# Rounding the last layer's two int8 weights inside the second and third attention of a four-layer transformer

## The edit

- Second attention: 32 blocks of 128 x 512 of both weights in natural layout are loaded by ScalarE's DMA queue, one in each slot, and VectorE takes the row maxima (`RowMaxima`).
- Third attention: 32 blocks of 128 x 512 in turned layout are loaded, multiplied by a row of inverse scales on GpSimd, rounded on VectorE and stored to HBM as bf16, at most one in a slot (`RowRounding`). Five times TensorE turns a broadcast of inverse scales into that row through a transpose bank. GpSimd's order of weight splits has these multiplications at fixed places. The staging ring of turned values goes from four places to two in the second and third attention.
- Fourth attention: all work on W2's rows goes.
- Last feed-forward: all work on W1's rows goes; both rounded weights are loaded from HBM. The first products of rounded weights move ahead (`INT_BEHIND`). Rounding is an addition and a subtraction without clip; of the 16 hidden tiles six instead of two are rounded on VectorE alone, ten instead of eleven on VectorE and ScalarE, none instead of three on GpSimd. The bias row is added ahead of the tile loop, the products of large columns ahead of the rounding, and two of the four last additions are GpSimd's.

The core of the diff (the rest adapts addresses, semaphore counts and the numbering of the transpose banks, and removes the last uses of what went):

```diff
@@ -529,6 +538,130 @@
         }
 
 
+        class RowMaxima:
+
+
+            N = 32
+
+            def step_at(self, k):
+                return k - 8 if 8 <= k < 8 + self.N else None
+
+            def source(self, n):
+                rows = A["f3_w1n"] if n < 16 else A["f3_w2n"]
+                return rows[n % 16 // 4][:, n % 4 * 512:n % 4 * 512 + 512]
+
+            def act(self, e, k):
+                n = self.step_at(k)
+                if n is not None:
+                    if n >= 2:
+                        e.wait_ge(s_nmax, n - 1)
+                    e.dma_start(w_nat[n % 2][:, :], self.source(n)).then_inc(s_nat[n % 2], 16)
+
+            def dve(self, e, k):
+                n = self.step_at(k - 1)
+                if n is not None:
+                    a = n % 4
+                    to = q_sw1[:, n:n + 1] if n < 16 else w_am[:, a:a + 1]
+                    e.wait_ge(s_nat[n % 2], 16 * (n // 2 + 1))
+                    e.tensor_reduce(to, w_nat[n % 2][:, :], AX.X, ALU.max, apply_absolute_value=True).then_inc(s_nmax, 1)
+                    if n >= 16 and a == 3:
+                        r = (n - 16) // 4
+                        e.wait_ge(s_nmax, n + 1)
+                        e.tensor_reduce(q_sw2[:, r:r + 1], w_am[:, :], AX.X, ALU.max).then_inc(s_wrc, 1)
+
+        class RowRounding:
+
+
+            SPREADS = 5
+
+            def __init__(self):
+                slots = [13, 15]
+                for g in range(1, 7):
+                    slots += [16 * g + s for s in ((3, 5, 9, 11, 13, 15) if g % 2 else (3, 5, 9, 11, 15))]
+                slots += [113, 115, 117, 119]
+                self.spread, self.load, p = {}, {}, 0
+                for c in range(self.SPREADS):
+                    self.spread[slots.pop(0)] = c
+                    for _ in range(4 if c < 4 else 16):
+                        self.load[slots.pop(0)] = p
+                        p += 1
+                self.pieces = p
+
+            def chunk(self, p):
+                return min(p // 4, 4)
+
+            def source(self, p):
+                return A["f3_w1"][p // 4][:, p % 4, :] if p < 16 else A["f3_w2"][(p - 16) // 4][:, p % 4, :]
+
+            def target(self, p):
+                return w1_ints[:, p % 4, p // 4 * 512:p // 4 * 512 + 512] if p < 16 else w2_ints[:, p - 16, :]
+
+            def act(self, e, k):
+                p = self.load.get(k - 2)
+                if p is not None:
+                    e.wait_ge(s_wrnd, p + 1)
+                    e.dma_start(self.target(p), w_int[:, :]).then_inc(s_wout, 16)
+                p = self.load.get(k)
+                if p is not None:
+                    if p:
+                        e.wait_ge(s_wrnd, p)
+                    e.dma_start(w_raw[:, :], self.source(p)).then_inc(s_wraw, 16)
+
+            def act_spread(self, e, k, piece, bank):
+                c = self.spread.get(k - 2)
+                if c is not None:
+                    e.wait_ge(s_T, piece(k) + 1)
+                    e.activation(w_row[:, 0:256], bank(k)[:, 0:256], ACT.Copy).then_inc(s_thi, 1)
+
+            def dve(self, e, k, piece, bank):
+                c = self.spread.get(k)
+                if c is not None:
+                    if c == 0:
+                        e.wait_ge(s_wrc, 4)
+                    sw = q_sw1[:, 4 * c:4 * c + 4] if c < 4 else q_sw2[:, :]
+                    e.tensor_scalar(sw, sw, 1.0 / 127.0, 1e-8, ALU.mult, ALU.max).then_inc(s_wrc, 1)
+                    e.wait_ge(s_wrc, 4 + 2 * c + 1)
+                    if c:
+                        e.wait_ge(s_wspread, c)
+                    e.reciprocal(w_rc[:, :], sw).then_inc(s_wrc, 1)
+                c = self.spread.get(k - 2)
+                if c is not None:
+                    e.wait_ge(s_thi, piece(k) + 1)
+                    e.tensor_copy(w_row[:, 256:512], bank(k)[:, 256:512]).then_inc(s_tlo, 1)
+                p = self.load.get(k - 1)
+                if p is not None:
+                    e.wait_ge(s_wmul, p + 1)
+                    if p:
+                        e.wait_ge(s_wout, 16 * p)
+                    e.tensor_scalar(w_int[:, :], w_raw[:, :], MAGIC, -MAGIC, ALU.add, ALU.add).then_inc(s_wrnd, 1)
+
+            def pool(self, e, first, last, row_ready):
+                for k in range(first, last):
+                    c = self.spread.get(k)
+                    if c is not None:
+                        e.wait_ge(s_wrc, 4 + 2 * c + 2)
+                        if c:
+                            e.wait_ge(s_wmul, 4 * c)
+                        e.tensor_tensor(w_row[:, :].rearrange("p (a n) -> p a n", a=4),
+                                        w_rc[:, :].unsqueeze(2).to_broadcast([P, 4, P]),
+                                        one[:, 0:1].unsqueeze(2).to_broadcast([P, 4, P]), ALU.mult).then_inc(s_wspread, 1)
+                    p = self.load.get(k)
+                    if p is not None:
+                        e.wait_ge(s_wraw, 16 * (p + 1))
+                        e.wait_ge(s_tlo, row_ready(self.chunk(p)))
+                        e.tensor_tensor(w_raw[:, :], w_raw[:, :], w_row[:, :], ALU.mult).then_inc(s_wmul, 1)
+
+            def pe(self, e, k, take_turn_bank, piece):
+                c = self.spread.get(k - 2)
+                if c is not None:
+                    o = take_turn_bank(piece[k])
+                    e.wait_ge(s_wspread, c + 1)
+                    for a in range(4):
+                        mm = e.transpose(o[:, a * P:(a + 1) * P], w_row[:, a * P:(a + 1) * P], ident[:, :])
+                    mm.then_inc(s_T, 1)
+
...
@@ -813,6 +962,24 @@
                         split(e, "o", c.o + g, used, piece, cols=384, flat=True)
                         return
                     split(e, "o", c.o + g, used, piece, parts=l.hd)
+                if l is L2:
+                    for g in range(l.groups):
+                        at = 16 * g
+                        for piece in range(4):
+                            next_q(g, piece)
+                        if g:
+                            self.rounding.pool(e, at, at + 6 if g < l.groups - 1 else at + 16, self.row_ready)
+                        for piece in range(4):
+                            next_kv(g, piece)
+                        if g and g % 2 == 0:
+                            self.rounding.pool(e, at + 6, at + 12, self.row_ready)
+                        for piece in range(4):
+                            own_o(g, piece)
+                        if g == 0:
+                            self.rounding.pool(e, at, at + 16, self.row_ready)
+                        elif g < l.groups - 1:
+                            self.rounding.pool(e, at + 6 if g % 2 else at + 12, at + 16, self.row_ready)
+                    return
...
                         attend(self.unit_at(k))
                     for j in self.values.get(k, ()):
                         turn_values(j)
+                    if self.rounding:
+                        self.rounding.pe(e, k, take_turn_bank, self.row_piece)
                     for j, part in self.parts.get(k, ()):
                         project(j, part)
                     if 0 <= k - 2 < self.N:
...
+                    if self.maxima:
+                        self.maxima.act(e, k)
+                    if self.rounding:
+                        self.rounding.act(e, k)
                     if 0 <= k - 3 < self.N:
...
-                        if j.stage >= 4:
-                            old = [v for v in self.jobs if v.stage == j.stage - 4][0]
+                        if j.stage >= self.stages:
+                            old = [v for v in self.jobs if v.stage == j.stage - self.stages][0]
                             e.wait_ge(s_T, c.piece + self.v_piece[old.n] + 1)
-                        e.tensor_copy(xn[0:hd, j.stage % 4, 0:j.width], self.bank(j)[0:hd, 0:j.width]).then_inc(g_free, 1)
+                        e.tensor_copy(xn[0:hd, j.stage % self.stages, 0:j.width], self.bank(j)[0:hd, 0:j.width]).then_inc(g_free, 1)
                         return
...
                         e.tensor_tensor(ot[1], ps_o[0:hd, 0:SQ], ot[0].bitcast(F32), ALU.subtract).then_inc(s_olo, 1)
+                    if self.maxima:
+                        self.maxima.dve(e, k)
+                    if self.rounding:
...
@@ -1365,6 +1544,7 @@
 
         def f2_pool(e):
             split_all(e, "o", c2.o, c2.g - 4)
+            e.wait_ge(s_wout, 16 * row_rounding.pieces)
             split_all(e, "f", 1, c2.g - 4)
...
                     split(e, "q", c3.q + 2, None, k - 96)
-                for r, first in enumerate(W2_FIRST):
-                    if first + 6 <= k < first + 14:
-                        a, second = divmod(k - first - 6, 2)
-                        v = q_nat[r % 2][:, 512 * a:512 * a + 512]
-                        if not second:
-                            e.wait_ge(s4["w2_max"], r + 1)
```

(222 more changed lines are left out.)

118 lines of the change are left out of this document (34 added, 84 removed).

## What the kernel has to compute

```python
def _ste_quant_rows(a):
    scale = jnp.max(jnp.abs(a), axis=-1, keepdims=True) / 127.0
    scale = jnp.maximum(scale, 1e-08)
    q = jnp.clip(jnp.round(a / scale), -127.0, 127.0) * scale
    return a + jax.lax.stop_gradient(q - a)
def _linear8bit(x, W, b):
    col_max = jnp.max(jnp.abs(x), axis=tuple(range(x.ndim - 1)))
    outlier = col_max > THRESHOLD                       # 3.0
    x_in = jnp.where(outlier, 0.0, x)
    x_out = jnp.where(outlier, x, 0.0)
    y = _ste_quant_rows(x_in) @ _ste_quant_rows(W).T
    return y + x_out @ W.T + b
h = _linear8bit(x, W1, b1)                              # W1 is 2048 x 512
return _linear8bit(h, W2, b2)                           # W2 is 512 x 2048
...
x = x + _L1_xattn_ref(_layernorm(x), ctx_4096, ...)     # 16 heads of 96, keys: context and x
x = x + _L1_ffn_ref(...)
x = x + _L2_xattn_ref(_layernorm(x), ctx_4096, ...)     # 32 heads of 128, keys: context and x
x = x + _L2_ffn_ref(...)
x = x + _L3_xattn_ref(_layernorm(x), ctx_4096, ctx_4096, ...)   # 32 heads of 16
x = x + _L3_ffn_ref(_layernorm(x), L3_ffn_W1, L3_ffn_b1, L3_ffn_W2, L3_ffn_b2)
```

## Where the time went without the edit

| | |
|---|---|
| time, median of 3 (range) | 2096.34 us (2092.91 to 2097.01) |
| the profiled execution: its time / its span | 2093.76 / 2092.0 us |
| granted TensorE clock, mean | 0.977 of full speed |
| TensorE matmul busy | 1975.2 us, 94% |
| VectorE busy | 1463.6 us, 70% |
| ScalarE busy | 1157.9 us, 55% |
| GpSimd busy | 827.0 us, 40% |

### Profiler output for the unedited kernel

The page is one execution under the profiler, slowest core; times in us unless marked ns, Lnnn a source line. Parts: engine busy times, 40 slices in busy tenths (PEclk is TensorE's granted clock), DMA queues, the critical chain, the costliest instruction groups (busy, mean ns, idle before and its releaser), DMA issues.

```text
span 2092.0 us, 32276 instructions
## 1 busy us (share of the span) xinstructions
PE 1975.2 (94%) x11816; PEld 1673.6 (80%) x11824; DVE 1463.6 (70%) x2973; ACT 1157.9 (55%) x2367; POOL 827.0 (40%) x824
## 2 busy tenths in 40 slices
PE   6999999999889999979999999999998999987986
PEld 4888888888779888867889889889887778765763
DVE  6777787777666666656666666666674577876798
ACT  4766666666235555533655555555561377875543
POOL 6554554452633212053422322311145531544653
PEclk9999999999999999999999999999999999997998
DMA  4101110100211020120110010000001200211200
GB/s 152 51 23 50 51 51 31 51 21 21 89 43 38 21 53 13 29 70 30 41 51 21 21 51 21 26 36 21 24 32 60 68 21 8 75 61 61 101 26 21
DMA packets 35947, 90.76 MB, mean 43 GB/s; under 512 B 17104, under 2 KB 22480, under 8 KB 27856
## 3 DMA queue, kind: packets, MB, share of 16 engines
q1 hardware_dynamic: 35792, 88.70, 12.6%
HBM read 84.49 MB, written 1.05 MB: 41 GB/s over the span
## 4 chain that ended last, share of the span: by engine, by line
PE 81%; DVE 11%; POOL 3%; issue 2%; ACT 2%; DMA 1%; SPq 0%; DVEq 0%; POOLq 0%; ACTq 0%
PE ps_s L317 11%; PE ps_s L319 11%; PE ps_s L318 11%; PE ps_t L945 8%; PE ps_t L317 6%; PE ps_t L319 6%; PE ps_t L318 6%; PE ps_o L317 5%; PE ps_o L319 4%; PE ps_o L318 4%; PE ps_o L1689 3%; PE ps_t L1725 2%; PE ps_s L1675 2%; PE ps_t L952 1%; DVE f_e L1261 1%
## 5 line engine op out<-in xcount | busy, mean ns | idle before, releaser
L998 ACT ACTIVATE l_pt_hi<-ps_t 128x512 fp32r<-128x512 f32 (+1 forms) x512 | 244.4, 515 | 299.9 <-PE ps_t L945 298.7
L1057 DVE TENSOR_REDUCE nmax<-ps_s 128x1 f32<-128x768 f32 x192 | 183.8, 958 | 279.5 <-PE ps_s L319 277.5
L1065 DVE TENSOR_TENSOR l_pt_lo<-ps_t,l_pt_hi 128x512 fp32r<-128x512 f32 (+1 forms) x512 | 281.8, 582 | 4.9 <-ACT l_pt_hi L998 4.9
L1025 ACT ACTIVATE l_p<-ps_s,nmax 128x768 f32<-128x768 f32 x192 | 173.5, 904 | 160.8 <-DVE nmax L1057 160.1
L945 PE MATMUL ps_t<-ident,l_p 128*128 128x128 f32 x1664 | 236.6, 274 | 7.8 <-DVE l_pt_lo L1065 4.0
L317 PE MATMUL ps_o<-l_pt_hi,l_v_hi 128*128 128x256 f32 (+1 forms) x832 | 237.0, 285 | 5.9 <-DVE l_pt_lo L1065 5.9
L355 POOL TENSOR_TENSOR wo_hi<-raw_big,one 128x512 fp32r<-128x512 f32 (+2 forms) x100 | 102.9, 1029 | 346.6 <-PE ps_t L319 333.1
L945 PEld LDWEIGHTS ps_t<-ident,l_p 128*128 128x128 f32 x1664 | 198.3, 140 | 48.3 <-issue 8.3
L319 PE MATMUL ps_o<-l_pt_hi,l_v_lo 128*128 128x256 f32 (+1 forms) x832 | 234.9, 282 | 0.0
L318 PE MATMUL ps_o<-l_pt_lo,l_v_hi 128*128 128x256 f32 (+1 forms) x832 | 234.6, 282 | 0.0
L355 POOL TENSOR_TENSOR wq_hi<-raw_big,one 128x512 fp32r<-128x512 f32 (+1 forms) x104 | 114.0, 1096 | 259.4 <-PE ps_t L319 225.2
(11 more groups left out here) (410 smaller groups left out, 5398.4 us busy)
## 6 DMA issues: line engine op xcount, KB each, us to landing
raw_big<-in_l_wq SPq DMA_DIRECT2D x18, 1024.0 KB, 4.8
raw_big<-in_l_wo SPq DMA_DIRECT2D x18, 1024.0 KB, 4.8
raw_big<-in_f_w SPq DMA_DIRECT2D x7, 1024.0 KB, 4.9
raw_kv<-in_l_wkv SPq DMA_DIRECT2D x12, 512.0 KB, 5.8
raw_f<-in_f_w SPq DMA_DIRECT2D x4, 1024.0 KB, 4.9
q_nat<-in_f_w2n SPq DMA_DIRECT2D x4, 1024.0 KB, 5.1
q_nat<-in_f_w1n SPq DMA_DIRECT2D x4, 1024.0 KB, 4.9
raw_big<-in_l_wq SPq DMA_DIRECT2D x12, 192.0 KB, 3.1
```

What stands on the lines that cost most here:

```text
L998: e.activation(sp.pt[u % 2][0][:, k0:k0 + nk, qt * P:(qt + 1) * P], ps_t[p % 2][:, 0:nk * P].rearrange("p (k q) -> p k q", q=P), ACT.Copy) ...
L1025: e.activation(sp.p[:, k % 3, :], sp.p[:, k % 3, :] if l.rope else self.scores_out(k), ACT.Exp, bias=nmax[:, i:i + 1], scale=-1.0 if l.rop ...
L1057: e.tensor_reduce(nmax[:, i:i + 1], self.scores_out(k), AX.X, ALU.max, negate=True).then_inc(s_max, 1)
L1065: e.tensor_tensor(pt[1], ps_t[p % 2][:, 0:nk * P].rearrange("p (k q) -> p k q", q=P), pt[0].bitcast(F32), ALU.subtract).then_inc(s_tlo, 1)
```

## On the chip

The kernel now needs 1.6% less time.

| | before | after |
|---|---|---|
| time, median of 4 (range) | 2095.71 us (2092.91 to 2097.01) | 2060.32 us (2054.72 to 2061.42) |
| profiled execution: time / span | 2093.76 / 2092.0 us | 2061.42 / 2059.6 us |
| ratio, 95% interval | | 0.9839 [0.9826, 0.9852] |

The account below looks back on a forecast made before the run. The bound was taken to differ by stage: TensorE in the third attention, VectorE in the last layer's second linear map and last 40 us. 2096 us plus 10 added minus 36 removed gave 2070 us, range 2056 to 2086.

Parts of the forecast that it names:

- the term for the fourth attention: Fourth attention: losing bf16 transposes, 16 maxima and GpSimd and ScalarE rounding, its later half partly a cross-engine chain, saves 9 us.
- the one for the two linear maps: Last layer's linear maps: maxima and clips go, rounded-weight matmuls start earlier, TensorE's 60 us set the floor; saves 18 us.
- 10 us of cost: Second and third attention: 5.5 us of transposes on full TensorE, stalls of 2 us in the second, 3 us in the third.
- The last stretch would give 9 us: Final 40 us: eleven tiles' clips go, bias row moves ahead, half the output additions leave VectorE; saves 9 us.
- this rival: Third attention: VectorE waits about 1.5 us at each of 32 roundings, stalling TensorE, 48 us, giving 2108 us; slower had 0.04.

## Looking back

### Why the prediction was right in sign and range, and which sizes it missed

The main cause of the measured 33.7 us: the preparation of the last layer's rounded weights made TensorE work longer and wait in the fourth attention and in the last feed-forward, and it was moved to two attentions where TensorE is full and the others have room. With the three jobs of the fourth attention (maxima, scalings with conversions, turns) put back on tiles that are there anyway, with results that nobody uses, the changed kernel took 2077.5 us instead of 2060.3, ratio to before 0.9927 instead of 0.9839, so that part alone is worth 18.4 us. In the last feed-forward the moved weights are worth 10.2 us: its two linear maps took 115.7 us with only the last quantisation changed and 105.5 with the weights moved too, in the profiled runs. Against both stand 7.7 us more in the stretches ahead of the fourth attention. The second cause is the new last quantisation with its order of work: alone on the kernel before it gave 11.3 us (ratio 0.9946); taking it out of the changed kernel cost 17.4 us. Each part of the change is a win without the other: moving the weights with the old quantisation gave 16.3 us (ratio 0.9922).

The forecast was 26 us by the sum, 33.7 were measured, and 2060 us lies near the fast end of the range, 2056 to 2086. That it lies in the range is partly luck: the term for the fourth attention was half of what came, the one for the two linear maps more than a third too large, and they offset each other in part.

Point by point:

- **The second and third attention would hide the added VectorE and GpSimd work, for 10 us of cost in all.** Hidden it was: the second attention took 290.6 us before and 290.7 after with 32 more maxima of 0.67 us in it. The third took 580.2 and 585.3 us. The cost was priced as 5.5 us of TensorE for twenty transposes, 3 us of stalls there and 2 us in the second attention. The 5.5 us are a misreading: 0.274 us is the duration of one transpose, and transposes overlap, 1664 of them keeping TensorE busy for 236.6 us, 0.142 us each, which makes 2.8 us. The trace after shows 3.0 us for the twenty. TensorE's busy time in the third attention grew by 2.3 us and its idle time by 2.9 us (4.2 to 7.0): two waits, 1.5 us together, for VectorE's copy of the scale row out of the transpose bank, and 1.3 us more behind VectorE's low part of the probabilities. So stalls are the larger part of the 5.1 us, as forecast, and the second attention paid nothing. All the stretches ahead of the fourth attention grew by 7.7 us together. 2.7 of it lies between the attentions and may be chance: from the second to the third attention the eight profiled runs took 73.1 to 77.2 us.
- **The fourth attention would give 9 us.** This is the step that failed: it gave 18.6 us, 16.6 from first to last masked maximum and 2.0 behind it. The term was a guess at the later half of the stretch, as partly a chain across engines, and no row was behind its size. Of the 16.6 us, 5.6 are TensorE's time for the turns, 7.2 are idle time of TensorE (14.0 us before, 6.8 after), and 3.8 are its other matmuls taking less time. The idle time has its cause shown: maxima on VectorE put back alone made it 9.5 us, the turns 8.8, the scalings with conversions on GpSimd and ScalarE 9.5, and all three 13.6, although VectorE and ScalarE were busy for only 78% and 77% of the stretch before. By the medians the three cost 6.9, 9.2 and 3.8 us, each within 4 to 5 us. The last 3.8 us came with the granted clock: a mean of 0.96 of full speed before and 0.99 after, so nearly all of it at the upper of the two levels, 2.4 GHz, and a little more of it at 1.2 GHz before. How much of that the gaps brought about is not shown: two kernels with the same instructions and the same waits in this stretch ran it at 0.99 and 0.97, with 3.0 us between them. That the whole is not such chance is shown by the ratio of the run with all three put back.
- **The two linear maps would give 18 us, and TensorE would then be the floor.** Too high, 13.0 us, and the floor was misread. TensorE's busy time fell by 10.5 us and its idle time by 2.5. The turns of W1's rows are 4.7 us of it. Of the 84 matmuls that the stretch lost, 64 are these turns, and 20 only crossed its ends: 11 of the last group run behind it, since TensorE now turns the last largest entries ahead of them (2.8 us, seen alone when only the last quantisation and its order were changed, 118.5 to 115.7 us) and 9 of the first linear map ahead of it, about 2 us at 0.23 us each. One wait of TensorE is gone, 3.1 us for ScalarE's row of scales. After the change VectorE is busy 73.8 us and TensorE 73.6 us of the 80.2 us of the hidden tiles, so TensorE alone is not the floor. The clips and maxima of W1 are gone, but two things keep VectorE busy. The bias row, 2.5 us in the last stretch before, was given no price in its new place, where GpSimd is at work, and takes 5.5 us there. And the remaining VectorE instructions are slow while GpSimd splits weights, and GpSimd's splits did not change. That VectorE's slow instructions are what kept the other 5 us is argued from this, not shown by a run. The third row below is one hidden tile's `h` addition with GpSimd idle, the last one the same instruction with GpSimd at work (VectorE in order of time: start, us, instruction):

```profile
1984.63 0.74 DVE L2299 SCALAR_TENSOR_TENSOR q_t<-ps_o,q_sw,q_srow 128x512 f32<-128x512 f32 x1
1985.29 0.68 DVE L2296 TENSOR_TENSOR q_amx<-q_c,q_amx 128x512 f32<-128x512 f32 x1
1985.88 0.68 DVE L2305 TENSOR_TENSOR h<-q_t,h 128x512 f32<-128x512 f32 x1
...
1992.15 0.74 DVE L2299 SCALAR_TENSOR_TENSOR q_t<-ps_o,q_sw,q_srow 128x512 f32<-128x512 f32 x1
1992.81 1.27 DVE L2296 TENSOR_TENSOR q_amx<-q_c,q_amx 128x512 f32<-128x512 f32 x1
1994.01 1.78 DVE L2305 TENSOR_TENSOR h<-q_t,h 128x512 f32<-128x512 f32 x1
```

  GpSimd in the same microseconds:

```profile
1980.78 1.28 POOL L2067 TENSOR_TENSOR wo_lo<-raw_big,wo_hi 128x512 fp32r<-128x512 f32 x1
1989.28 1.56 POOL L2065 TENSOR_TENSOR wq_hi<-raw_f,one 128x512 fp32r<-128x512 f32 x1 [7.22 <-PE ps_s L328]
...
1993.61 1.63 POOL L2067 TENSOR_TENSOR wq_lo<-raw_f,wq_hi 128x512 fp32r<-128x512 f32 x1
1995.20 1.49 POOL L2065 TENSOR_TENSOR wq_hi<-raw_f,one 128x512 fp32r<-128x512 f32 x1
```

  A hidden tile takes VectorE 3.4 us (1984.63 to 1987.99) with GpSimd idle and 5.9 us (1992.15 to 1998.00) beside it. The instructions that read one operand from PSUM stay at 0.74 us. By the Trainium skill, SBUF — State Buffer, section "SBUF: two separate sides", a VectorE instruction with two SBUF inputs and a GpSimd instruction take one pair of ports in turn, each for its whole length; the trace agrees, 0.68 against 1.78 us.
- **The last stretch would give 9 us.** Right: 38.8 us before, 30.3 after (with 11 more matmuls in it), and 30.3 also with the quantisation changed alone. Clips, bias row and GpSimd's three tiles (2.16 and 2.06 us for each of its two clipped roundings) leave it.
- **VectorE might stand 1.5 us at each of the 32 roundings and stall TensorE.** It did not: VectorE never stood idle ahead of one of the 32 roundings, and TensorE is busy 299.2 of 300 us of the third attention. The loads land after 3.1 us in the median, and it is GpSimd that waits for them, 215 us in total; TensorE has no wait for GpSimd in that stretch, so it costs nothing. The 2108 us of this rival put 48 us in the place of the 10 us of cost.

The four errors (9.6 us more than the 9 of the fourth attention, 5.0 less than the 18 of the linear maps, 0.5 less than the 9 of the last stretch, and 2.3 less cost than 10) add up to the 6.4 us by which the spans moved more than the 26 us that were forecast.

What stays open: the two parts of the change measured singly sum to 27.6 us (16.3 and 11.3), together they give 33.7, with an uncertainty of about 5 us on the difference. A stall seen only when the old quantisation meets the new order of rounded products has that size: TensorE waits 3.2 us for rounded tiles of x, and its matmuls then start every 0.43 us instead of every 0.23, which costs 3.0 us more. But the early turn of the last largest entries, 2.8 us in the linear maps, was in both single measurements and so is counted twice in the 27.6; what else then joins the two parts is not shown.

### What to carry to other kernels

Side work moved from a stretch where several engines take turns into one where TensorE alone is full cost little: nothing in the second attention and 5 us in the third, even with loads and stores to HBM on top. Price such work in the stretch that it leaves by what it does to TensorE there, its own instructions and the idle time behind the others': an engine at 78% with room between its instructions still delayed TensorE here. Price a group of instructions that overlap by the group's busy time, not by one duration times the count: here that was 3.0 us and not 5.5. Before calling an engine's busy time a floor, look whether its instructions there are at their uncontended length. And when stretches are compared, look whether the same work lies between the same ends.

### What the runs showed of the hardware that was not expected

- The granted clock moved the fourth attention by 3 us with the same work. The changed kernel and the one with only the last quantisation put back run the same instructions there and have the same waits, yet took 228.6 us at a mean clock of 0.99 and 231.6 us at 0.97, with TensorE busy 221.8 and 224.8 us. With the maxima put back on VectorE, 1549 matmuls took 226.9 us at 0.96 against 221.8 us for 1548.
- One stall of TensorE cost about twice its length. With the old quantisation put back, TensorE waited 3.2 us for rounded tiles of x after matmuls that had started every 0.23 us; the next ones started every 0.43 us at a granted clock of 0.50 (1.2 GHz) where it had been 1.00 (2.4 GHz), and 6.2 us passed, on top of the wait, for work that takes 3.2 us in the changed kernel.
- GpSimd was not uniformly harmful to VectorE. Beside it two-input SBUF instructions went from 0.68 to as much as 1.78 us, and a rounding with one SBUF input (add and subtract, fp32 to bf16) from 0.43 to 1.40 us; the reduction over one SBUF tile stayed at 0.67 to 0.68 us.
